# Row scatters moved within a beat, and roundings of the last passes moved from VectorE to ScalarE

## The diff under test

In the beats before 60 a row scatter is issued in step 1, right behind the low part of the heads, and no longer at the end of step 3. The scatters of the first three portions are spread anew over beats 20 to 60. The last two router parts of a portion (the weights of the picks) come two beats later, and the tags of the second picks move by a step and up to a beat. The rows of the second routed pass are loaded ahead of the second weights of the first two. From pass 24 on ScalarE rounds all four activations. The returned rows are loaded one pass later, and one chunk's addition moves from pass 27 to pass 26.

```diff
-          26: tuple((c, k) for c in (3, 4) for k in range(2)), 27: tuple((c, k) for c in (5, 6, 7) for k in range(2))}
+          26: tuple((c, k) for c in (3, 4, 5) for k in range(2)), 27: tuple((c, k) for c in (6, 7) for k in range(2))}
+
+ROUNDED_FROM = 24
 STORE_AT = {25: 0, 26: 1, 27: 2}
-LOAD_AT = {23: (0, 1, 2), 24: (3, 4, 5), 25: (6, 7)}
+LOAD_AT = {24: (0, 1, 2, 3, 4), 25: (5, 6, 7)}
-SPREAD = ((8, 3), (10, 3), (11, 3), (12, 3), (13, 3), (14, 2), (14, 3), (16, 3), (15, 2), (15, 3))
+SPREAD = ((8, 3), (10, 3), (11, 3), (12, 3), (13, 3), (14, 2), (14, 3), (16, 3), (17, 3), (18, 3))
-TAG_AT, AGAIN_AT = (27, 44, 54), ((61, 3), (62, 3))
+TAG_AT, AGAIN_AT = (27, 43, 55), ((61, 3), (62, 3))
...
-    if 17 <= t < 61:
-        each = lambda u: int(u % 4 != 2) if u < 40 else 1 + u % 2 if u < 50 else 2 - u % 2
-        first = sum(each(u) for u in range(17, t))
+    if 20 <= t < 61:
+        each = lambda u: (2, 1, 0, 1)[u % 4] if u < 40 else 1 if u < 52 else 2
+        first = sum(each(u) for u in range(20, t))
...
             for part in range(2):
                 for entry in range(2):
                     load_weights(entry, part)
-            load_rows(1)
+                if part == 0:
+                    load_rows(1)
...
+                if s == 1 and t < 60:
+                    scatter(t)
                 if s == 2 and group(t):
                     add_turned(t)
+                if s == 3 and t >= 60:
+                    scatter(t + 1)
...
-                if s == 3:
-                    scatter(t + 1)
...
-                    for d in ((), (0,), (1,), ())[c]:
+                    for d in ((), (0,), (1,), (2, 3) if m >= ROUNDED_FROM else ())[c]:
...
-                if s == 2 and t in TAG_AT:
+                if s == 3 and t in TAG_AT:
                     tag_second(TAG_AT.index(t))
...
-                    if c >= 2:
+                    if c >= 2 and m < ROUNDED_FROM:
```

## The program it belongs to

```python
xn = layernorm(x)                                   # x: (16, 256, 128)
# attention: 16 heads, 8 content + 32 rotary dims
attn = softmax(where(causal, q @ k.T * scale, -inf))
a = (attn @ v) @ W_o
# mixture of experts
probs = softmax(xn @ Wg); vals, idx = top_k(probs, 2)
w = vals / (sum(vals) + 1e-9)
y_e = silu(xn @ W1[e] + b1[e]) @ W2[e] + b2[e]      # 8 experts, 128 -> 512 -> 128
shared = silu(xn @ Ws1 + bs1) @ Ws2 + bs2
out = x + a + sum_k w_k * y_idx_k + 0.1 * shared
```

## Where the time went without the edit

| | |
|---|---|
| time, median of 3 runs | 680.36 us (678.16 to 685.67) |
| time of the profiled execution | 676.96 us |
| its span | 674.9 us |
| TensorE busy | 620.5 us, 92% |
| ScalarE busy | 513.8 us, 76% |
| VectorE busy | 509.7 us, 76% |
| GpSimd busy | 443.8 us, 66% |

### One profiled run, no edit

How to read it: one execution, slowest core, us unless ns; L and a number is a source line. 1 busy time by engine, 2 the same in 40 slices (tenths; PEclk the granted TensorE clock), 3 DMA queues, 4 the chain that set the end, 5 groups by cost and what they waited for, 6 DMA issues and landing times.

```text
span 674.9 us, 16438 instructions
## 1 busy us (share of the span) xinstructions
PE 620.5 (92%) x5478; PEld 538.5 (80%) x5478; DVE 509.7 (76%) x1320; ACT 513.8 (76%) x1068; POOL 443.8 (66%) x455
## 2 busy tenths in 40 slices
PE   4789998899999899999989999988899999999985
PEld 3788887788888788888878888877578888888873
DVE  7677788776788777778886777966587677876778
ACT  3678887788887788888778888877586768766852
POOL 5877777698888779797877967475102666567620
PEclk9989999999999999999999999999999999999998
DMA  6303113032230312201100000013689888842466
GB/s 174 118 3 111 66 50 108 10 120 63 68 112 14 121 43 88 76 27 43 42 15 30 23 31 18 7 59 80 200 298 359 301 285 285 262 147 90 135 238 218
DMA packets 45553, 76.56 MB, mean 113 GB/s; under 512 B 6289, under 2 KB 27774, under 8 KB 45470
## 3 DMA queue, kind: packets, MB, share of 16 engines
q1 hardware_dynamic: 40430, 65.83, 30.4%
q0 software_dynamic: 4608, 9.58, 4.1%
q10 hardware_dynamic: 432, 0.10, 0.1%
HBM read 48.25 MB, written 26.65 MB: 111 GB/s over the span
## 4 chain that ended last, share of the span: by engine, by line
PE 66%; DVE 16%; ACT 6%; issue 6%; DMA 3%; POOL 2%; SPq 1%; DVEq 0%; ACTq 0%
PE bank L1759 7%; PE bank L2028 7%; PE projections L1932 5%; PE bank L1932 5%; PE bank L1810 4%; PE bank L1796 4%; PE bank L2033 3%; DVE mx L1340 3%; PE bank L1774 3%; PE bank L1799 3%; PE bank L1777 3%; DVE rot L1325 2%; PE projections L1743 2%; ACT QK L1042 2%; PE bank L1813 2%
## 5 line engine op out<-in xcount | busy, mean ns | idle before, releaser
L1042 ACT ACTIVATE QK<-bank 120x512 fp32r<-120x512 f32 x256 | 154.7, 605 | 26.9 <-PE bank L1759 19.5
L1036 ACT ACTIVATE prob<-bank 128x384 f32<-128x384 f32 x256 | 127.5, 499 | 52.4 <-PE bank L1799 52.2
L1340 DVE TENSOR_REDUCE mx<-bank 128x3 f32<-128x384 f32 x256 | 140.9, 550 | 19.9 <-PE bank L1777 17.7
L1759 PE MATMUL bank<-identr,heads_parted 128*120 128x128 f32 x1024 | 135.2, 257 | 12.2 <-DVE mx L1340 5.5
L960 POOL DMA_INDIRECT expert_outs<-prob,out_row x80 | 84.5, 1056 | 85.6 <-DVE out_row L1644 41.8
L852 POOL TENSOR_TENSOR heads_parted<-rot,heads_parted 128x640 fp32r<-128x640 f32 x64 | 99.8, 1559 | 39.9 <-ACT heads_parted L1069 38.8
L1759 PEld LDWEIGHTS bank<-identr,heads_parted 128*120 128x120 f32 x1024 | 104.0, 139 | 20.7 <-DVE mx L1340 9.4
L847 POOL TENSOR_TENSOR rot<-rot,t 128x512 f32<-128x512 f32 x64 | 82.1, 1283 | 30.1 <-DVE t L1333 29.9
L1658 DVE TENSOR_TENSOR QK<-vaug,QK 128x512 fp32r<-128x512 f32 x112 | 77.7, 699 | 30.0 <-ACT QK L1172 17.2
L1774 PE MATMUL bank<-QK 120*128 120x256 f32 x256 | 93.3, 365 | 6.1 <-DVE mT L1358 3.3
L1796 PE MATMUL bank<-QK 122*128 122x256 f32 x256 | 89.1, 348 | 2.0 <-DMA QK<-mT 1.7
(11 more groups left out here) (273 smaller groups left out, 1507.3 us busy)
## 6 DMA issues: line engine op xcount, KB each, us to landing
QK<-weight_parts SPq DMA_DIRECT2D x32, 512.0 KB
weight_parts<-wb SPq DMA_DIRECT2D x18, 512.0 KB, 3.3
wb<-weight_parts SPq DMA_DIRECT2D x16, 512.0 KB
rot<-expert_rows SPq DMA_DIRECT2D x16, 264.0 KB
xn<-in_L_ffn_W SPq DMA_DIRECT2D x16, 256.0 KB, 3.7
xn_parts<-wb SPq DMA_DIRECT2D x16, 256.0 KB, 2.6
heads_parted<-xn_parts SPq DMA_DIRECT2D x8, 512.0 KB
QK<-expert_outs SPq DMA_DIRECT2D x8, 512.0 KB, 7.6
```

The source lines that it names most:

```text
L1036: act_f(prob[:, g % 2 * HG + n, :], ST_PS[n % 2][:, 0:3 * P], ACT.Exp, scale=SCALE).then_inc(s_exp, 1)
L1042: act_f(stacked(g, i), B_PS[bank_of(k)][0:KQ, :].rearrange("p (h t) -> p h t", h=HG), ACT.Copy)\
L1340: V.tensor_reduce(mx[:, g % 2, 0:3, n], B_PS[bank_of(k)][:, 0:3 * P].rearrange("p (a c) -> p a c", a=3), AX.X, ALU.max, negate=True).then_ ...
L1759: ins = nc.tensor.transpose(B_PS[bank_of(k)][0:KQ, n * P:(n + 1) * P].bitcast(F32R), parted(g)[:, j * PH + 2 * n + odd, :], identr[:, :])
```

## Forecast, written ahead of the run

The prediction took TensorE to bound the kernel nearly everywhere, with VectorE ending the last passes. The scatter move counted 0, and 1.1 + 1.7 us, about 2.8 us off, gave 677.5 us, range 672.5 to 682.5 us.

## On the chip

Slower: a run takes 1.7% more time than it did.

The changed kernel takes 690.52 us (median of 10 runs, 688.93 to 695.38) against 679.73 us of the kernel before in the same comparison: a ratio of 1.0167, with a 95% interval of 1.0134 to 1.0200. It is slower, by 1.3 to 2.0%. The profiled execution took 695.38 us, 4.9 us above its median, and that of before 676.96 us, 2.8 us under its own, so the traces differ by more (18.8 us in span) than the medians (10.8 us).

A forecast was written before the change was run, and what follows sets the result against it.

The forecast's parts named there:

- The step that failed: Attention stage: a moved scatter fits GpSimd's 29.9 us of waiting for VectorE's product, so the move counts 0 ± 3 us.
- The rival: Attention: two scatters before GpSimd's addition delay rotation, copy, split about 1 us in some ten beats; 688 us; chance 0.07.
- TensorE's small wait for GpSimd: Attention stage: GpSimd's own products hold TensorE up only 4.3 us in three waits, most hardly moved by the change.
- The last passes: End of kernel, where VectorE ends the chain: four roundings of 0.43 us moved to ScalarE take 1.7 us off.
- TensorE's wait of 1.9 us for the last block of tokens: Last passes: later loads of returned rows should remove this wait, but the gain is largely hidden under VectorE's.
- The load of the second routed rows: Start of the routed passes: issued two loads earlier, it should take away TensorE's wait of 1.1 us.

## Afterwards

### Why the prediction was wrong

The prediction was 677.5 us, 2.8 us faster; the kernel took 690.5 us, 1.7% slower than before.

**The main cause of the measured outcome** is the place of the row scatters alone: ahead of GpSimd's addition of the turned part they delay ScalarE's copy of the heads, and behind that copy ScalarE empties TensorE's banks late. ScalarE's wait for the addition rose from 0.6 to 19.6 us, and TensorE's wait for an emptied bank from 2.6 to 12.3 us; TensorE's granted clock fell six times, five of them behind a wait for ScalarE, and 8.8 of the 17.1 us that the profiled execution lost ahead of the routed passes are slower matmuls. With only the scatters put back behind the addition (and the tags of the second picks a step earlier with them) the changed kernel took 669.8 us; with only this move made in the kernel before it took 693.9 us against 678.2 us.

**The step that failed** was that a scatter, in its new place, "fits into the time that GpSimd waits for VectorE's product, 29.9 us", so that the move counts as 0, give or take 3 us. It cost 15.7 us in the kernel before and about 21 us in the changed one. The 29.9 us were read rightly, and so was the scatter's price of 1.0 us. But the 29.9 us came in 27 waits over 64 beats. Of the 24 beats with a normalised row (0.8 us, two beats of four) from 60 to 470 us in the trace of before, 18 had no idle time between the row and the addition and the other six 0.92 us at most, and the change put scatters into 18 of the 24. A total of idle time was taken for room in each beat. With the normalised rows moved behind the addition and the scatters left in their new place, the kernel took 679.9 us, 0.3% over the kernel before in place of 1.7%, with no scatter moved. That is about half of what the place costs; the other half was not taken apart.

**The rival was named and given too small a chance.** Two scatters ahead of the addition, which delay rotation, copy and split by 1 us in some ten beats, 688 us in all, were the strongest way to be slower, but over 1% slower got a chance of 0.07. The start of its mechanism, a late addition and a late copy, is what the runs show. It did not have the way from there to TensorE, through the banks that ScalarE empties behind the copy, nor the clock, so that its 688 us came close to 690.5 us partly by luck. And one scatter was enough in the beats in which GpSimd works five small products (2.2 us) besides the normalised row: with only the scatters moved, 12.4 of ScalarE's 15.3 us of waiting lie in the beats with these products, 6.6 us of it where a single scatter stands.

**TensorE's small wait for GpSimd** (4.3 us before, 3.3 us after) was read as a sign that GpSimd could be delayed freely. The delay did not come through that wait: it came through ScalarE, which stands between two of GpSimd's products and serves TensorE's banks from the same queue. TensorE was already waiting 2.6 us there before the change.

**The last passes: the term came, the gain is not shown.** Predicted were 1.7 us off VectorE's end, from four roundings behind the arrival of the returned rows. From the start of VectorE's first addition of returned rows (652.13 us) to the end of its last addition (671.40 us and 0.69 us more) the kernel before took 20.0 us; the changed kernel took 18.3 us (672.56 to 690.87). But that first addition itself came later, 166.1 us behind the first routed turn against 162.7 us before, so that from that turn to the end the changed kernel's trace is no shorter (187.2 us against 185.5 us). TensorE's wait of 1.9 us for the last block of tokens went, as predicted; in its place the last turns wait 4.1 us behind VectorE (1.6 us before), which itself waits 4.2 us for the first returned rows (2.2 us before).

**The load of the second routed rows** was to take away a wait of 1.1 us. In the changed kernel 0.4 us is left of it, but with the same early load the wait was 1.2 us when the scatters were put back, and 0.9 us when only the part behind the attention stage was put into the kernel before. So this gain is not shown. With that part alone the kernel took 675.9 us against 678.2 us, a ratio of 0.9969 (0.9933 to 1.0004): close to the 2.8 us predicted for it, and just not clear of nothing.

**The spread and the later weights of picks** had no term in the prediction. With the scatters in their old place the rest of the change starts the routed passes 6.1 us earlier. A part of that may be a wait that went: the first scatter of the kernel before waited 3.51 us on GpSimd for its places, and across that beat the gap between the two kernels grows by 3.7 us, but three beats later it is only 2.3 us, before it grows again. How the 6.1 us come about stays open.

### What to carry to other kernels

A total of idle time says how much room there is, not where: ahead of an instruction on an engine that works in order, look at the very beats into which work is moved, and at what already fills them. Follow an engine's product to its consumer's other duties as well: GpSimd hardly ever held TensorE directly (3.3 us in all), but ScalarE waited for it at the head of the queue that frees TensorE's banks. When one part of a change fails, put it back alone before the whole is given up: here the rest was worth 1.3% against the kernel before.

### What the runs showed of the hardware

- TensorE's granted clock fell behind some short waits, but not behind every one. In the changed kernel it was 0.62 over the 3.5 us after a wait of 1.87 us that ended at 158.6 us, and after one of 3.09 us that ended at 400.1 us it was 0.50, the 1.2 GHz level, through a whole stretch of 3 us (402 to 405); one of its six drops in the attention stage came behind waits of only 1.01 and 0.47 us (to 219.0 and 220.0 us). With only the scatters moved in the kernel before, waits of 2.30 us (to 307.1 us) and 2.46 us (to 337.8 us) left the clock at 1.00. With waits of at most 0.5 us for the same bank (the changed kernel with its scatters behind the addition) no stretch of 3 us from 60 to 510 us was below 1.00. What tells the waits with a drop from those without one is not shown.
- A row scatter holds GpSimd for 1.0 us, while its data land 2.4 to 5.0 us (median 4.1 us) after the issue, by the trace of before. The Trainium skill, page "Perfetto Trace Analysis", section "DMA Instruction — SWDGE (GPSIMD)", says that the profiler's end of such an instruction is when the descriptors have been generated, not when the data have moved; the trace agrees, and only the first of the two times stands in the way of GpSimd's next product.
